# Expert weight preparation through three raw buffers, and the top-k rounds respread, in a fused patch-embedding, retention and expert-choice kernel

## The edit

- The attention weight semaphore is split: `d_weights` covers the small matrices, `d_mats` the four transfers of W1 and W2. TensorE waits for the first only, VectorE for the second ahead of its maxima.
- There are three raw buffers. The third lies in the part of the hidden layer's tile `h1` that the first group's narrow tiles leave free; `hidden(e)` packs those tiles densely. Half j = 2n + k uses buffer j mod 3 and is loaded after `lo` of half j - 3, in two transfers of 512 KB. The first three are loaded not at the start but behind image 1's load.
- `am` and `wscale` exist twice, so the reduction and scales of expert n + 1 need not wait for expert n.
- `hi` of both halves is on ScalarE; GpSimd keeps only the all-reduce.
- The preparation steps are attached elsewhere (`prepare_steps`): in images 0 and 1 behind the last score mask, later `reduce(n, 1)` and `scales` one step later, `hi(n, 1)` and `lo(n, 1)` later.
- The text of image i + 2 is loaded at `post` of image i, behind the stores.
- The top-k rounds are spread as 3, 1, 1, 1, 1, 1, 1 and the last 2, `topk` comes after `("attn", i + 1, 4)` instead of ahead of `norm2`, and `norm2` ahead of the last three rounds.

```diff
-        front += [(GAP[8], ("attn", i, 8))] + choose(1)
+        front += choose(3) + [(GAP[8], ("attn", i, 8))] + choose(1)
         if more:
-            front += [(0, ("attn", i + 1, 0))] + choose(1)
-        front += [(GAP[9], ("attn", i, 9))] + choose(2)
+            front += [(0, ("attn", i + 1, 0))]
+        front += [(GAP[9], ("attn", i, 9))] + choose(1)
         if more:
             front += [(0, ("norm1", i + 1))]
-        front += [(GAP[10], ("attn", i, 10))] + choose(2)
+        front += [(GAP[10], ("attn", i, 10))]
         if more:
             front += [(GAP[1], ("attn", i + 1, 1))] + choose(1)
             front += [(GAP[2], ("attn", i + 1, 2))] + choose(1)
-        front += [(0, ("post", i))] + choose(2)
+        front += [(0, ("post", i))] + choose(1)
         if more:
             front += [(GAP[3], ("attn", i + 1, 3))]
+        front += [(0, ("norm2", i))] + choose(1)
+        if more:
+            front += [(GAP[4], ("attn", i + 1, 4))]
         front += choose(ROUNDS)
         if chosen is not None:
             front += [(0, ("topk", chosen))]
-        front += [(0, ("norm2", i))]
-        if more:
-            front += [(GAP[4], ("attn", i + 1, 4))]
...
-    for n in range(2):
-        for key, step in ((("attn", n, 5), ("reduce", n, 0)), (("attn", n, 7), ("reduce", n, 1)),
-                          (("attn", n, 9), ("scales", n)), (("attn", n, 9), ("hi", n, 0)), (("attn", n, 9), ("hi", n, 1)),
-                          (("post", n), ("lo", n, 0)), (("attn", n, 11), ("lo", n, 1))):
-            at.setdefault(key, []).append(step)
+    for key, step in ((("attn", 0, 6), ("reduce", 0, 0)), (("attn", 0, 6), ("reduce", 0, 1)),
+                      (("attn", 0, 6), ("reduce", 1, 0)), (("attn", 0, 9), ("scales", 0)),
+                      (("attn", 0, 9), ("hi", 0, 0)), (("attn", 0, 9), ("hi", 0, 1)), (("attn", 1, 1), ("lo", 0, 0)),
+                      (("attn", 1, 6), ("lo", 0, 1)), (("attn", 1, 6), ("reduce", 1, 1)), (("attn", 1, 9), ("scales", 1)),
+                      (("attn", 1, 9), ("hi", 1, 0)), (("attn", 1, 9), ("hi", 1, 1)), (("attn", 2, 1), ("lo", 1, 0)),
+                      (("attn", 2, 6), ("lo", 1, 1))):
+        at.setdefault(key, []).append(step)
     for n in range(2, NE):
-        for key, step in ((("mm2", n - 2, 0, 0), ("reduce", n, 0)), (("mm2", n - 2, 1, 0), ("reduce", n, 1)),
-                          (("mm1", n - 1, 2), ("scales", n)), (("mm1", n - 1, 3), ("hi", n, 0)),
-                          (("mm1", n - 1, 3), ("hi", n, 1)), (("mm1", n - 1, 5), ("lo", n, 0)),
-                          (("mm1", n - 1, 7), ("lo", n, 1))):
+        for key, step in ((("mm2", n - 2, 0, 0), ("reduce", n, 0)), (("mm2", n - 2, 1, 1), ("reduce", n, 1)),
+                          (("mm1", n - 1, 3), ("scales", n)), (("mm1", n - 1, 3), ("hi", n, 0)),
+                          (("mm1", n - 1, 5), ("lo", n, 0)), (("mm1", n - 1, 7), ("hi", n, 1)),
+                          (("mm1", n, 1), ("lo", n, 1))):
...
+        holes = h1[:, :, :, :, :].rearrange("p e k f n -> p e (k f n)").bitcast(F32)
+        raw = [raw2[:, k, :].rearrange("p (a b) -> p a b", a=2) for k in range(2)]
+        raw.append(holes[:, :, FO * SL // 2:FO * SL // 2 + WH // 2])
...
-                    if i >= 2:
-                        sp.wait_ge(c_h2, i - 1)
+
+                def load_text(i):
                     sp.dma_start(h[:, i % 2, 2, :], txt[i]).then_inc(d_h[i % 2], 16)
...
-                load_raw(0, 0)
-                load_raw(0, 1)
...
                         load_image(i + 1)
+                        if i == 0:
+                            load_text(1)
+                            load_raw(0, 0)
+                            load_raw(0, 1)
+                            load_raw(1, 0)
...
+                        if i + 2 < B:
+                            load_text(i + 2)
...
-                        if n + 1 < NE:
-                            load_raw(n + 1, k)
+                        if 2 * n + k + 3 < 2 * NE:
+                            load_raw((2 * n + k + 3) // 2, (k + 1) % 2)
...
-                    elif step[0] == "hi" and step[2] == 0:
-
-                        n = step[1]
+                    elif step[0] == "hi":
+
+                        n, k = step[1:]
                         act.wait_ge(p_sc, 4 * n + 4)
...
                     dve.wait_ge(s_v, 3)
+                    dve.wait_ge(d_mats, 16 * 4)
...
-                    elif step[0] == "hi" and step[2] == 1:
-                        n = step[1]
-                        pool.wait_ge(p_sc, 4 * n + 4)
...
-                        pool.tensor_scalar(wr[:, n % 2, 1, 0, :], raw[:, 1, :], wscale[:, 1:2], None, ALU.mult)\
-                            .then_inc(p_hi[1], 1)
```

More of the change, by code:

```diff
@@ L354, in build, with half_of, hidden, split_half @@
         h1 = sb("h1", [P, 2, 2, FO, SL], F16)
-        raw = sb("raw", [P, 2, WH])
+        raw2 = sb("raw2", [P, 2, WH])
+        holes = h1[:, :, :, :, :].rearrange("p e k f n -> p e (k f n)").bitcast(F32)
+        raw = [raw2[:, k, :].rearrange("p (a b) -> p a b", a=2) for k in range(2)]
+        raw.append(holes[:, :, FO * SL // 2:FO * SL // 2 + WH // 2])
+        def half_of(n, k):
+            return raw[(2 * n + k) % 3]
+        def hidden(e):
+            n = SIZES[group_of(e)] * CAP
+            return h1[:, e % 2, :, :, :].rearrange("p k f n -> p (k f n)")[:, 0:2 * FO * n]\
+                .rearrange("p (k f n) -> p k f n", k=2, f=FO)
+        def split_half(n, k, part):
+            return wr[:, n % 2, k, part, :].rearrange("p (a b) -> p a b", a=2)
         aw32 = h1f[:, :, :, :].rearrange("p a b n -> p (a b n)")[:, 0:NR * D]\
@@ L383, in build @@
         d_x, d_h = sem("d_x"), [sem("d_txt0"), sem("d_txt1")]
[L384 removed]
+        d_cst, d_decay, d_pos, d_we, d_weights, d_mats = (
+            sem("d_" + n) for n in ("cst", "decay", "pos", "we", "weights", "mats"))
         d_w = [[sem(f"d_w{k + 1}_{e}") for e in ("even", "odd")] for k in range(2)]
[L387 removed]
+        d_raw = [sem(f"d_raw{k}") for k in range(3)]
         d_out = [sem("d_out0"), sem("d_out1")]
@@ L754, in second @@
                             last = pe.matmul(pf[:, 2 + dh, 0:n], wr[:, e % 2, 1, wp, o:o + P],
-                                             h1[:, e % 2, hp, f, 0:n], start=k == 0, stop=k == 3 * FO - 1)
+                                             hidden(e)[:, hp, f, :], start=k == 0, stop=k == 3 * FO - 1)
                             k += 1
@@ L1194, in split @@
                     q, k, n = (FO * e + f) // 2, f // 2, SIZES[group_of(e)] * CAP
-                    hi, pair = h1[:, e % 2, 0, f - 1:f + 1, 0:n], h1f[:, q % 2, :, 0:n]
+                    hi, pair = hidden(e)[:, 0, f - 1:f + 1, :], h1f[:, q % 2, :, 0:n]
                     scale = wsc[:, e % NE, 1:2]
@@ L1202, in split @@
                         dve.wait_ge(c_hh, ACT_PAIRS * e + k - sum(j < k for j in DVE_PAIRS) + 1)
-                    dve.scalar_tensor_tensor(h1[:, e % 2, 1, f - 1:f + 1, 0:n], pair, scale, hi, ALU.mult, ALU.subtract)\
+                    dve.scalar_tensor_tensor(hidden(e)[:, 1, f - 1:f + 1, :], pair, scale, hi, ALU.mult, ALU.subtract)\
                         .then_inc(c_hl, 1)
                 def prepare_reduce(n, k):
-                    if n:
-                        dve.wait_ge(p_amr, n)
-                    dve.wait_ge(d_raw[k], 16 * (n + 1))
-                    last = dve.tensor_reduce(am[:, k:k + 1], raw[:, k, :], AX.X, ALU.max, apply_absolute_value=True)
+                    if n >= 2:
+                        dve.wait_ge(p_amr, n - 1)
+                    j = 2 * n + k
+                    dve.wait_ge(d_raw[j % 3], 32 * (j // 3 + 1))
+                    last = dve.tensor_reduce(am[:, n % 2, k:k + 1], half_of(n, k), AX.XY, ALU.max,
+                                             apply_absolute_value=True)
                     if k:
```

46 lines of the change are left out of this document (25 added, 21 removed).

## What the kernel has to compute

```python
patches = raw_pixels.reshape(B, C, 14, 16, 14, 16).transpose(0, 2, 4, 1, 3, 5).reshape(B, 196, 768)
h = einsum('bnd,de->bne', patches, W_embed) + b_embed + pos_embed
h = concatenate([h, txt], axis=1)
# retention with 8 heads of 32, on x = layernorm(h)
q, k, v = (einsum('bshd,hde->bshe', xh, W) for W in (Wq, Wk, Wv))
scores = einsum('bnhd,bmhd->bhnm', q, k) * D[None]      # causal decay mask
ret = groupnorm(einsum('bhnm,bmhd->bnhd', scores, v)) * gn_w + gn_b
gated = x @ W1
h = h + (gated * sigmoid(gated) + ret) @ W2
# expert choice, 8 experts, on x = layernorm(h)
probs = softmax(einsum('ntd,ed->nte', x, gate_w), axis=-1)
g, m = top_k(probs.transpose(0, 2, 1), 81)              # each expert takes 81 of 324 tokens per image
hid = gelu(einsum('nekd,edf->nekf', x[batch, m], w1))   # 256 -> 1024
h = h.at[batch, m].add(g[..., None] * einsum('nekf,efd->nekd', hid, w2))
```

## Where the time went without the edit

| | |
|---|---|
| timed runs, median | 2096.03 us |
| profiled execution, its own time | 2102.84 us |
| its span | 2101.0 us |
| mean granted TensorE clock | 0.909 |
| PE busy | 1734.9 us (83%) |
| DVE busy | 1310.2 us (62%) |
| ACT busy | 794.5 us (38%) |
| POOL busy | 797.4 us (38%) |

### Its profile

The page is one execution under the profiler, slowest core; times in us unless marked ns, Lnnn a source line. Parts: engine busy times, 40 slices in busy tenths (PEclk is TensorE's granted clock), DMA queues, the critical chain, the costliest instruction groups (busy, mean ns, idle before and its releaser), DMA issues. The chain is left out here.

```text
span 2101.0 us, 37989 instructions
## 1 busy us (share of the span) xinstructions
PE 1734.9 (83%) x15037; PEld 1348.1 (64%) x15037; DVE 1310.2 (62%) x3275; ACT 794.5 (38%) x1494; POOL 797.4 (38%) x606
## 2 busy tenths in 40 slices
PE   2566676557999899989998999989998999789897
PEld 1444665456777567757776777767775777566576
DVE  3677676677656665676667565766567656844422
ACT  0110232233444344424444344434443444335455
POOL 0120243225442444325432544244433543264454
PEclk9666876778999899989999999989998999989999
DMA  9665565766787677768777678757876877345575
GB/s 158 87 141 99 70 131 168 151 128 159 162 159 153 139 161 157 151 112 168 159 157 145 121 152 161 149 136 155 160 150 131 168 159 153 84 135 154 152 202 163
DMA packets 215210, 304.60 MB, mean 145 GB/s; under 512 B 60386, under 2 KB 189626, under 8 KB 196602
## 3 DMA queue, kind: packets, MB, share of 16 engines
q1 hardware_dynamic: 138930, 123.86, 37.0%
q10 hardware_dynamic: 20552, 135.65, 18.9%
q0 software_dynamic: 55552, 42.68, 12.8%
HBM read 242.52 MB, written 59.41 MB: 144 GB/s over the span
## 5 line engine op out<-in xcount | busy, mean ns | idle before, releaser
L732 PE MATMUL pf<-xin,wr 128*128 128x324 f16 (+1 forms) x3456 | 491.0, 291 | 67.1 <-ACT h1f L870 42.5
L1348 POOL DMA_INDIRECT out_dram<-y,slout x200 | 363.1, 1815 | 420.8 <-ACT y L898 369.0
L754 PE MATMUL pf<-h,wr 128*128 128x324 f16 (+1 forms) x3456 | 485.6, 296 | 0.5 <-issue 0.5
L732 PEld LDWEIGHTS pf<-xin,wr 128*128 128x128 f16 x3456 | 316.0, 99 | 199.7 <-ACT h1f L870 63.4
L1203 DVE SCALAR_TENSOR_TENSOR h<-h1f,wsc,h 128x648 f16<-128x648 f32 (+1 forms) x288 | 242.2, 843 | 299.4 <-ACT h L878 296.7
L754 PEld LDWEIGHTS pf<-h,wr 128*128 128x128 f16 x3456 | 325.5, 101 | 117.3 <-issue 1.3
L1333 POOL DMA_INDIRECT xg<-x_split,idx x256 | 261.6, 1022 | 258.6 <-PE pf L712 144.3
L870 ACT ACTIVATE h1f<-pf,wsc 128x324 f32<-128x324 f32 (+1 forms) x576 | 276.7, 497 | 205.3 <-PE pf L732 198.2
L887 ACT COPY yT<-pf 128x324 f32<-128x324 f32 (+1 forms) x144 | 57.3, 399 | 549.6 <-PE pf L754 549.6
L533 PE MATMUL pa<-we,xt 128*98 128x256 f32 x768 | 175.0, 385 | 0.0
L878 ACT ACTIVATE h<-h1f,wsc 128x648 f16<-128x648 f32 (+1 forms) x216 | 167.5, 775 | 7.0
(11 more groups left out here) (144 smaller groups left out, 2332.9 us busy)
## 6 DMA issues: line engine op xcount, KB each, us to landing
wr<-w_split ACTq DMA_DIRECT2D x128, 1024.0 KB, 6.8
xt<-in_x_dram SPq DMA_DIRECT2D x160, 196.0 KB, 6.5
xt<-in_x_dram SPq DMA_DIRECT2D x96, 189.0 KB, 12.0
raw<-in_L_ffn_w_dram SPq DMA_DIRECT2D x16, 1024.0 KB, 10.0
w_split<-wr SPq DMA_DIRECT2D x16, 1024.0 KB, 5.1
xe<-in_x_dram SPq DMA_DIRECT2D x32, 196.0 KB, 9.6
out_dram<-h SPq DMA_DIRECT2D x32, 196.0 KB
x_split<-xhl SPq DMA_DIRECT2D x32, 196.0 KB
```

What stands on the lines that cost most here:

```text
L732: last = pe.matmul(pf[:, m % 2, 0:n], wr[:, e % 2, 0, wp, o:o + P], xin[:, e % 2, hf, xp, 0:n], start=k == 0, stop=k == 5)
L754: last = pe.matmul(pf[:, 2 + dh, 0:n], wr[:, e % 2, 1, wp, o:o + P], h1[:, e % 2, hp, f, 0:n], start=k == 0, stop=k == 3 * FO - 1)
L1348: pool.indirect_dma_start(out=out_rows, out_offset=bass.IndirectOffsetOnAxis(ap=slout[0:n, g % 2, e % NE, c:c + 1], axis=0), in_=y[0:n, e ...
```

## On the chip

The kernel now needs 1.6% less time.

The changed kernel took 2062.64 us (median of 4 runs, 2060.05 to 2063.84) against 2097.31 us before (4 runs, with the three shown). The ratio is 0.9835, 95% interval 0.9813 to 0.9856: 34.7 us or 1.65% faster. The forecast was a gain of 54.5 us and 2041.5 us. The direction held, the gain is a third smaller: 2062.64 us lies in the range of 2012 to 2072, but outside the forecast's own 2024 to 2056 and 4 us from rival (a)'s 2067.

A forecast was written before the change was run, and what follows sets the result against it. VectorE was taken to bound 240 to 495 us, TensorE most of the rest. Gains 40 + 6 + 7.5 + 1 = 54.5 us turn the profiled 2102.8 into 2048.3, as median 2041.5 us; range 2012 to 2072.

The forecast's parts named there:

- rival (a): 240 to 495 us: the wait moves to ScalarE, 33 instead of 13 us of new waits; time 2067, chance 0.20.
- term 1: 240 to 495 us: VectorE's waits for raw weight transfers all go, 39.9 us (bounds 0 and 39.9).
- Both reasons given: 240 to 495 us: loads go out at least one half-step (15 to 30 us) earlier through later-needed buffers and an unblocked queue.
- term 2: GpSimd's multiplies no longer slow VectorE: 13 us in 240 to 495 us, 6.7 us in images 0 and 1.
- What the two become: 240 to 495 us: 53 us of VectorE time gone, less 13 us of new waits; net 40 us, bounds 20 and 50.
- signs named for being wrong: Scale waits on ScalarE above 20 us, all-reduce waits above 10 us, or a group period off by over 2 us.
- term 3: Start: fold waits only for the small matrices, so the first embedding matmul comes earlier; 6 us taken, 4.4 to 6.2 possible.
- the upper bound: Start: embedding begins at 26.2, 6.2 us earlier, if the small matrices land by 23.
- term 4: Images 0 and 1: moved preparation around the masks gains 0.8 us, 7.5 us with GpSimd's 6.7; late raw data costs up to 5.
- term 5: Top-k images: respread rounds turn TensorE's three waits into one; 1 us gained over eight images, bounds 12 gained and 15 lost.
- VectorE's total up to there is the same: Top-k images: VectorE's work before the index transpose is unchanged, only idle time changes; choice packed at about 935.9, transpose before at 935.58.
- From the profile to the median: Whole kernel: timed median taken 6.8 us below the profiled execution, turning 2048.3 into 2041.5 us.

The follow-up runs named there:

- e4: Kernel before with only the text load moved to the residual sum of two images ahead, two raw buffers kept: 2086.03 us, ratio 0.9943.
- e7: Changed kernel with the text load back in front of the residual sum's wait, three raw buffers kept: 2062.61 us, ratio 0.9815.
- e6: Changed kernel with the second reduction and the scales of experts 2 to 7 one step earlier, where they were before: 2048.66 us, ratio 0.9753.
- e2: Kernel before with only the second half's high part moved from GpSimd to ScalarE: 2086.20 us, ratio 0.9939.
- e3: Kernel before with only the respread of the top-k rounds: 2105.06 us, ratio 1.0030.
- e5: Changed kernel with the top-k rounds and second norm back in the old order: 2055.90 us, ratio 0.9786.
- e11: Changed kernel with the edits of e6 and e5, and the index transpose behind the expert step that followed it: 2018.70 us, ratio 0.9614.
- e9: Changed kernel with the edits of e6 and e5 together: 2040.07 us, ratio 0.9711.

## Review

### Why the prediction was right in direction and short in size

**Raw transfers (term 1): right.** No wait for raw data is left from 200 to 500 us. Both reasons given count: e4 shows 12 of the 40 us to be the blocked queue, and e7 that it no longer matters with three buffers. e6 has 3.8 us of such waits again, so the margin is narrow.

**GpSimd off VectorE (term 2): right.** 13.5 us measured from image 4 to 8, and a 3-element step of 0.16 instead of 3.51 us in image 0. e2, which changes nothing else, has 21.2 us less VectorE time over the whole kernel, where the rows gave 20. By the Trainium skill's rule of a lock for the whole instruction (SBUF — State Buffer, Who interferes with whom) it would have been up to 42 us, an estimate with the recorded 5.45 us. e2 speaks for the rows; whether VectorE is let go early or the multiply ends ahead of its recorded end, no run tells.

**What the two become: this step failed in its size.** I set the new waits at 13 us (bounds 3 and 33); they are 28.5 us, near rival (a)'s 33. Of the signs named for being wrong, the waits for the scales on ScalarE are above 20 us (23.6), those on the all-reduce stay below 10 (6.2). So rival (a), which had a chance of 0.20, describes this stretch better than the forecast does, but for the late raw data in image 0. I had named the place, the scales in the same step as the high part that needs them, and priced it at 1 to 2 us six times. It is 3.9 us on average, up to 5.7, on ScalarE, and what stands in its queue are the Gelus for which TensorE waits (26.4 us there). e6 moves two steps by one place and gets 14 us back. The other part, VectorE's longer waits for ScalarE, came with the second multiply: with it alone they rise from 14.1 to 25.4 us (e2), which is nearly all of the 13 us that I had set for both parts.

**The start (term 3): right,** 6.7 us against 6, with the fold at 22.9, as the upper bound supposed.

**Masks and images 0 to 2 (term 4): right in sum,** 9.9 us against 7.5. The raw data was there: no wait for it in image 0. How the 9.9 us divide is open: e2's profile has 3.5 us of the 6.7 that term 2 gave to these images.

**Top-k rounds (term 5): queue counted right, sign wrong.** The gating sum comes 2.9 us earlier (forecast 2), the second norm 4.3 (forecast 4), and there is one wait of 6.65 us at the index (at 895.35). But the step "VectorE's total up to there is the same" failed: the index comes 1.3 us later than before, where I had 0.3. The split at 888.50 takes 2.20 us instead of 0.88. It runs beside GpSimd's subtraction (888.05, 1.97 us), which comes earlier with the second norm. In the kernel before, that subtraction (933.95) ran beside a step of the state mask, 1.43 us at 934.44 where it takes 0.43 now, behind the packing. That GpSimd causes both is read from the overlap. I put the result at 1 us gained; e3 (7 us slower) and e5 (6.7 faster without it) say lost.

**From the profile to the median.** I took the median after to lie 6.8 us below the profiled time, as before. It lies 0.7 above. That is 7.5 of the 21 us by which 2041.5 was missed, and it has nothing to do with the kernel.

So of 54.5 us forecast, 13 were lost in image 3 to 8, where e6 gets them back at the scales, and 5 in image 8 to 31, at the rounds; the rest agrees within 2 or 3 us. The time still lies in the range only because the range was drawn out to rival (a)'s time.

### What to carry to other kernels

When every engine walks one list of steps, a wait is paid by what is queued behind it: before removing a stall, place each producer at least one step ahead of its consumer on the other engine, and price the wait by the queue behind it. Attach a change's parts one at a time: here three small edits gave as much as the whole, and two others took back 20 us unseen. The version with both mended is 23 us faster than the change, and with the index transpose moved as well 44 us. Where TensorE waits shortly ahead of a fall of its clock, independent work put there can be worth more than the wait: here 3 us for each 1 us.

### What the runs showed of the hardware

In e11 the half-clock stretch of image 14 is 10.2 us, in e9, with a wait of 1.0 us more ahead of it, 17.1; but e9 has stretches of 10.2 to 20.5 us behind the same waits. The period behind a choosing image goes with it: 62.1 us with 10.2, 64.1 to 64.6 with 17.1, 65.7 with 20.5 (e9, images 10 to 26), so a microsecond more at half clock costs about a third of one there. The same kernel parts can differ by 2 to 3 us per image between kernels that do the same there (43.9 and 46.2 to 47.4 us from image 0 to 1), and the longer ones have more time at half clock. Beside a GpSimd multiply recorded as 5.45 us, a VectorE step of 3 elements took 3.51 us instead of 0.16 and ended 1.7 us ahead of the multiply's recorded end; with eight such multiplies gone VectorE was busy 21.2 us less (e2).
